# Variance update in pairs, a query-split last group of distance attention, and re-ordered work in angular attention

## The diff under test

- Seams: the new x's variance is worked out for two tiles at once by four tensor-tensor operations, and the first of them (rstd times variance) waits only for rstd. Minus the mean is written before the variance, and ScalarE's centring waits for the variance's semaphore.
- RWKV mix: the second half's keys are activated ahead of the first half's centring; in sublayer 3 the table of the exponential is loaded right after the gates, ahead of the scaling of x, and no longer at the start of sublayer 4.
- Distance attention, last group: its three regions are now: key tiles 3 and 2 against queries 0 to 255 (nothing masked), tiles 1 and 0 (masked), and the rest of tiles 3 and 2 (masked). Context, its copy, and the output projection are done for queries 0 to 255 (near) first, then for 256 to 511 (far).
- Angular attention: the denominators' middle steps are written to PSUM instead of SBUF; the angles of half 0 come ahead of the scaling of x in half 1; the turns of heads 0 and 1 and the copy of heads 0 stand between the last running sums; each projection waits for the weighted sums of its own bank only.

```diff
     def next_variance(self, eng, n, h):
 
-        gp, part, base = self.nc.gpsimd, slice(2 * h, 2 * h + 2), n * HALVES + h
-        eng.wait_ge(self.rstd_ready[0], base + 1)
-        eng.wait_ge(self.cov_ready, 3 * base + 3)
-        for t in tiles_of(h):
-            gp.tensor_scalar(self.grown[:, t:t + 1], self.moments[0][:, t, 1:2], self.rstd[0][:, t:t + 1],
-                             self.cross[:, t:t + 1], ALU.mult, ALU.add).then_inc(self.grow_step, 1)
-        for t in tiles_of(h):
-            eng.wait_ge(self.grow_step, n * TT + t + 1)
-            gp.tensor_scalar(self.x_var[:, t:t + 1], self.grown[:, t:t + 1], self.rstd[0][:, t:t + 1],
-                             self.x_var[:, t:t + 1], ALU.mult, ALU.add).then_inc(self.x_var_ready, 1)
-        eng.wait_ge(self.x_var_ready, 2 * base + 3)
+        gp, part, steps = self.nc.gpsimd, slice(2 * h, 2 * h + 2), 3 * (n * HALVES + h)
+        r, grown = self.rstd[0][:, part], self.grown[:, part]
+        eng.wait_ge(self.rstd_ready[0], n * HALVES + h + 1)
+        gp.tensor_tensor(grown, r, self.moments[0][:, part, 1], ALU.mult).then_inc(self.grow_step, 1)
+        eng.wait_ge(self.cov_ready, 3 * (n * HALVES + h) + 3)
+        eng.wait_ge(self.grow_step, steps + 1)
+        gp.tensor_tensor(grown, grown, self.cross[:, part], ALU.add).then_inc(self.grow_step, 1)
+        eng.wait_ge(self.grow_step, steps + 2)
+        gp.tensor_tensor(grown, grown, r, ALU.mult).then_inc(self.grow_step, 1)
+        eng.wait_ge(self.grow_step, steps + 3)
+        gp.tensor_tensor(self.x_var[:, part], self.x_var[:, part], grown, ALU.add).then_inc(self.x_var_ready, 1)
+        eng.wait_ge(self.x_var_ready, n * HALVES + h + 2)
...
         moments = self.aggregate(eng, 0, h, self.statistics(0, h, source, made))
+        self.minus_means(eng, h, moments)
         self.variance(eng, 0, h, moments)
-        self.minus_means(eng, h, moments)
 
...
             activate_gates(0)
+            activate_keys(1)
             core.centre_on_scalar(eng, n, 0, y_tile, in_psum=False)
-            activate_keys(1)
             activate_gates(1)
+            if n == 3:
+
+                core.preload(eng, ACT.Exp)
             core.norm_x_on_scalar(eng, n + 1, 0)
...
-        REGIONS = [(3,), (2, 0), (1,)]
+        BLOCKS = [[(3, 0, 512)], [(2, 0, 384), (0, 0, 128)], [(1, 0, 256)]]
+        LAST_BLOCKS = [[(3, 0, 256), (2, 0, 256)], [(1, 0, 256), (0, 0, 128)], [(3, 256, 256), (2, 256, 128)]]
+
+        def blocks(r):
+
+            group, j = divmod(r, 3)
+            per_region = LAST_BLOCKS if group == 3 else BLOCKS
+            at = sum(m for region in per_region[:j] for _, _, m in region)
+            found = []
+            for t, first, m in per_region[j]:
+                found.append((t, first, m, at))
+                at += m
+            return found
 
...
             for group in range(4):
-                f, par = divmod(group, 2)
-                for j, (t, m) in enumerate(((3, 1), (2, 2), (1, 1))):
-                    eng.wait_ge(exp_ready, 4 * group + (4 if group < 3 else 4 * j + 4))
-
-                    col = T_COL[t][0] + T_COL[t][1] - P
+
+                diagonal = ((384, 1), (768, 2), (1152, 1)) if group < 3 else ((640, 2), (1024, 2))
+                for j, (col, m) in enumerate(diagonal):
+                    eng.wait_ge(exp_ready, 4 * group + (4 if group < 3 else 4 * j + 8))
...
-            core.preload(eng, ACT.Exp)
...
-            context(0)
+            context("C0", 0, slice(0, T))
             for j in range(3):
                 last_weights(j)
-            context(1)
+            for h, use in enumerate(("C1 near", "C1 far")):
+                context(use, 1, tokens_of(h))
             core.preload(eng, ACT.Sigmoid)
...
-            def context(group, tiles, masks=3):
+            def context(group, tiles, j=None):
 
                 f, par = divmod(group, 2)
-                eng.wait_ge(masked, 3 * group + masks)
-                for t in tiles:
-                    for k in range(4):
-                        mm = te.matmul(psA[0][32 * k:32 * k + 32, 0:T_COL[t][1]], v_pad[:, t, head(f, par, k), :],
-                                       wts[:, group % GROUPS, k, cols(t)], start=t == TT - 1 and par == 0,
-                                       stop=group == 3 and t == 1 or group == 1 and t == 0, skip_group_check=True)
+                if j is None:
+                    eng.wait_ge(masked, 3 * group + 3)
+                elif j == 0:
+                    eng.wait_ge(exp_ready, 4 * group + 4)
+                else:
+                    eng.wait_ge(masked, 3 * group + j)
+                every = [b for i in range(3) if j is None or i == j for b in blocks(3 * group + i)]
+                for tile in tiles:
+                    for t, first, m, at in every:
+                        for k in range(4):
+                            if t == tile:
+                                mm = te.matmul(psA[0][32 * k:32 * k + 32, first:first + m],
+                                               v_pad[:, t, head(f, par, k), :], wts[:, group % GROUPS, k, at:at + m],
+                                               start=t == TT - 1 and par == 0,
+                                               stop=group == 3 or group == 1 and t == 0, skip_group_check=True)
 ...
             after("C0")
             context(2, (3, 2, 1, 0))
-            context(3, (3,), 1)
+            context(3, (3, 2), 0)
+            context(3, (1, 0), 1).then_inc(filled, 1)
             eng.wait_ge(dist_ready, 48)
             output(0, range(TT))
-            context(3, (2, 0), 2)
-            context(3, (1,), 3).then_inc(filled, 1)
-            after("C1")
-            output(1, range(TT))
+            after("C1 near")
+            output(1, tiles_of(0))
+            context(3, (3, 2), 2).then_inc(filled, 1)
+            after("C1 far")
+            output(1, tiles_of(1))
...
+                second_part, total, guarded, inverse = (psQ[h][:, 256 + 2 * H3 * k:256 + 2 * H3 * (k + 1)].rearrange(
+                    "p (t j) -> p t j", t=2) for k in range(4))
                 steps = [
-                    lambda: ve.tensor_tensor(d1[:, half, :], sums[:, :, 0:H3], cos[:, half, 0:H3], ALU.mult),
-                    lambda: ve.tensor_tensor(d2[:, half, :], sums[:, :, H3:2 * H3], sin[:, half, 0:H3], ALU.mult),
-                    lambda: ve.tensor_tensor(d3[:, half, :], d1[:, half, :], d2[:, half, :], ALU.add),
-                    lambda: ve.tensor_scalar_add(d4[:, half, :], d3[:, half, :], 1e-6),
-                    lambda: ve.reciprocal(d1[:, half, :], d4[:, half, :]),
-                    lambda: ve.tensor_tensor(cos_q[:, half, :], cos[:, half, 0:H3], d1[:, half, :], ALU.mult),
-                    lambda: ve.tensor_tensor(sin_q[:, half, :], sin[:, half, 0:H3], d1[:, half, :], ALU.mult),
+                    lambda: ve.tensor_tensor(first_part[:, half, :], sums[:, :, 0:H3], cos[:, half, 0:H3], ALU.mult),
+                    lambda: ve.tensor_tensor(second_part, sums[:, :, H3:2 * H3], sin[:, half, 0:H3], ALU.mult),
+                    lambda: ve.tensor_tensor(total, first_part[:, half, :], second_part, ALU.add),
+                    lambda: ve.tensor_scalar_add(guarded, total, 1e-6),
+                    lambda: ve.reciprocal(inverse, guarded),
+                    lambda: ve.tensor_tensor(cos_q[:, half, :], cos[:, half, 0:H3], inverse, ALU.mult),
+                    lambda: ve.tensor_tensor(sin_q[:, half, :], sin[:, half, 0:H3], inverse, ALU.mult),
                 ]
...
+            def copy_heads(t):
                 if t >= 2:
                     eng.wait_ge(o_psum, t - 1)
                 for k in range(2):
                     eng.wait_ge(headsT_psum, 2 * t + k + 1)
                     nc.scalar.copy(headsT[:, t % 2, 4 * k:4 * k + 4, :], psT[k][:, :]).then_inc(headsT_ready, 1)
+
-            core.copy_turned(eng, n, 0)
-            core.centre_on_scalar(eng, n - 1, 1, last_y, in_psum=False)
-            core.norm_x_on_scalar(eng, n, 1)
-            core.scratch_free(eng, n)
-            eng.wait_ge(core.half_ready, 2)
-            angles(0)
-            core.copy_turned(eng, n, 1)
-            rounded(0)
-            rounded(1)
-            angles(1)
-            for m in range(2, N):
-                rounded(m)
...
+            core.copy_turned(eng, n, 0)
+            core.centre_on_scalar(eng, n - 1, 1, last_y, in_psum=False)
+            core.scratch_free(eng, n)
+            eng.wait_ge(core.half_ready, 2)
+            angles(0)
+            core.norm_x_on_scalar(eng, n, 1)
+            core.copy_turned(eng, n, 1)
+            rounded(0)
+            rounded(1)
+            angles(1)
+            for m in range(2, N - 1):
+                rounded(m)
+            copy_heads(0)
+            rounded(N - 1)
+            for t in range(1, TT):
+                copy_heads(t)
             core.centre_on_scalar(eng, n, 0, y_tile)
...
-                if t == 0:
-                    eng.wait_ge(weighted, 2 * N)
```

(73 more changed lines are left out.)

5 lines of the change are left out of this document (1 added, 4 removed).

## What the kernel has to compute

```python
x = x + _layernorm(_L1_ffn_ref(_layernorm(x, axis=-1), ...), axis=-1)    # sublayer 3, RWKV mix
x = x + _layernorm(_L2_attn_ref(_layernorm(x, axis=-1), ...), axis=-1)   # sublayer 4, distance attention
x = x + _layernorm(_L2_ffn_ref(_layernorm(x, axis=-1), ...), axis=-1)    # sublayer 5, RWKV mix
x = x + _layernorm(_L3_attn_ref(_layernorm(x, axis=-1), ...), axis=-1)   # sublayer 6, angular attention
# distance attention, 16 heads of 16
dist = jnp.maximum(q_norm - 2.0 * qk + jnp.swapaxes(k_norm, -2, -1), 0.0)
scores = jnp.exp(-gamma[None, :, None, None] * SCALE * dist)
scores = jnp.where(mask, scores, 0.0)             # no sum over keys to divide by
out = jnp.einsum('bhst,bhtd->bhsd', scores, vh)
# angular attention, 16 heads, values of 64
cos_KV = jnp.cumsum(cos_k * V, axis=1)
sin_KV = jnp.cumsum(sin_k * V, axis=1)
heads = cos_q * cos_KV + sin_q * sin_KV
denom = cos_q * jnp.cumsum(cos_k, axis=1) + sin_q * jnp.cumsum(sin_k, axis=1) + EPS
heads = heads / denom
```

## Where the time went without the edit

| what | us |
|---|---|
| three timed runs | 368.88, 371.17, 371.37; median 371.17 |
| the profiled execution's own time | 369.44 |
| its span on the slowest core (the eight: 361.7 to 367.7) | 367.7 |
| TensorE busy in the span | 310.1 (84%) |
| VectorE, ScalarE, GpSimd busy | 227.3, 167.0, 137.0 |
| share of the chain that ended last: TensorE, GpSimd, VectorE, issue, ScalarE | 49%, 14%, 12%, 11%, 10% |
| granted TensorE clock, mean of this core | 0.912 |
| last group's exponentials in distance attention, from and busy | 231.81, 6.60 |
| last mask after them (GpSimd), from and busy | 238.47, 0.63 |
| steps 3, 4 and 6 of the second half's denominators (VectorE, L2288, L2289, L2291) | 0.83, 1.18, 1.94 |
| GpSimd idle twice in angular attention, before 297.17 and before 299.45 | 1.68 and 0.99 |

### Profiler output for the unedited kernel

The page is one execution under the profiler, slowest core; times in us unless marked ns, Lnnn a source line. Parts: engine busy times, 40 slices in busy tenths (PEclk is TensorE's granted clock), DMA queues, the critical chain, the costliest instruction groups (busy, mean ns, idle before and its releaser), DMA issues.

```text
span 367.7 us, 5918 instructions; the slowest of 8 cores (361.7 to 367.7 us)
## 1 busy us (share of the span) xinstructions
PE 310.1 (84%) x2262; PEld 230.2 (63%) x2262; DVE 227.3 (62%) x538; ACT 167.0 (45%) x320; POOL 137.0 (37%) x177
## 2 busy tenths in 40 slices
PE   2799889899999998979598868768789968999990
PEld 2477679775477798758365513446547636878780
DVE  5388744839779886664626869552749882240347
ACT  1364267639351255045633573945557221246430
POOL 2300330570964458060630022442335976045011
PEclk9899678989999999987989969996989996999996
DMA  6610029020000000005020000002542000000001
GB/s 181 181 50 4 0 84 254 7 88 0 0 4 2 0 2 4 2 1 137 1 86 2 0 2 0 2 1 67 188 139 91 2 0 1 2 0 0 2 14 43
DMA packets 13888, 15.08 MB, mean 41 GB/s; under 512 B 3490, under 2 KB 12708, under 8 KB 13604
## 3 DMA queue, kind: packets, MB, share of 16 engines
q1 hardware_dynamic: 12704, 14.41, 13.1%
q10 hardware_dynamic: 1156, 0.29, 0.4%
HBM read 14.17 MB, written 0.52 MB: 40 GB/s over the span
## 4 chain that ended last, share of the span: by engine, by line
PE 49%; POOL 14%; DVE 12%; issue 11%; ACT 10%; DMA 2%; ACTq 1%; POOLq 0%; DVEq 0%
POOL l_Bt L1361 4%; PE bank L1064 4%; PE bank L2450 4%; PE bank L2404 3%; PE bank L1072 3%; ACT l_wts L1989 3%; POOL l_tot L1348 2%; PE bank L283 2%; PE bank L2043 2%; PE bank L2111 2%; DMA arena<-l_bo_dram 2%; PE bank L1757 2%; PE bank L900 2%; PE bank L2084 2%; POOL grown L140 2%
## 5 line engine op out<-in xcount | busy, mean ns | idle before, releaser
L248 POOL TENSOR_TENSOR y_rstd<-y_var,minus_half 128x2 f32<-128x2 f32 x14 | 10.9, 778 | 101.2 <-DVE y_var L110 101.2
L1882 DVE TENSOR_SCALAR l_wts<-bank,l_k_norm 128x384 f32<-128x384 f32 (+2 forms) x64 | 30.2, 543 | 8.5 <-PE bank L2096 8.5
L1532 PEld LDWEIGHTS bank<-l_Ct,l_Bt 64*128 64x128 f32 x448 | 25.7, 188 | 4.2 <-issue 2.4
L1532 PE MATMUL bank<-l_Ct,l_Bt 64*128 64x64 f32 x448 | 26.7, 273 | 0.0
L1943 POOL TENSOR_SCALAR_AFFINE_SELECT l_wts<-l_wts 128x512 f32<-128x512 f32 (+1 forms) x12 | 9.2, 790 | 41.6 <-ACT l_wts L1989 38.6
L189 ACT ACTIVATE xn<-x,x_rstd 128x256 f32<-128x256 f32 x26 | 11.8, 500 | 23.4 <-POOL x_rstd L248 22.0
L98 DVE BATCH_NORM_STATS2 y_stats<-bank 128x6 f32<-128x256 f32 x20 | 8.1, 424 | 22.0 <-PE bank L2450 13.2
L1486 PE MATMUL bank<-xnT,arena 128*128 128x512 f32 x48 | 21.5, 596 | 0.0
L1361 POOL TENSOR_TENSOR l_Bt<-l_Bt,l_tot 128x512 f32<-128x512 f32 x12 | 13.4, 1119 | 18.6 <-PE bank L1532 18.6
L2330 POOL TENSOR_TENSOR l_kv_lo<-l_kv,l_kv_hi 128x1024 fp32r<-128x1024 f32 x7 | 16.6, 2372 | 9.4 <-ACT l_kv_hi L2366 9.4
L1262 DVE TENSOR_TENSOR l_Ct<-l_Ct,l_tot 128x512 f32<-128x512 f32 x12 | 15.9, 1322 | 5.6 <-issue 4.8
(11 more groups left out here) (284 smaller groups left out, 822.9 us busy)
## 6 DMA issues: line engine op xcount, KB each, us to landing
arena<-l_W_dram SPq DMA_DIRECT2D x4, 1024.0 KB, 8.4
arena<-l_W_in_dram SPq DMA_DIRECT2D x1, 2056.0 KB, 11.7
arena<-l_W_V_dram SPq DMA_DIRECT2D x1, 1024.0 KB, 6.7
arena<-l_W_O_dram SPq DMA_DIRECT2D x1, 1024.0 KB, 8.5
arena<-l_Wq_dram SPq DMA_DIRECT2D x2, 256.0 KB, 2.8
arena<-l_Wk_dram SPq DMA_DIRECT2D x2, 256.0 KB, 3.5
arena<-l_Wv_dram SPq DMA_DIRECT2D x2, 256.0 KB, 4.2
arena<-l_Wo_dram SPq DMA_DIRECT2D x2, 256.0 KB, 6.2
```

Of the source, the lines that this page charges most:

```text
L1532: mm = te.matmul(level_banks[i % 3][b][:, to:to + DS], Bt[r, p, q * P:(q + 1) * P], late[r], start=True, stop=True, skip_group_check=True)
L1882: ins = ve.tensor_scalar(wts[:, (2 * f + par) % GROUPS, k, cols(t)], core.bank[score_bank[m]][:, T_COL[t][0] - first:T_COL[t][0] - first + ...
```

## Expected

It took waits for GpSimd at seams and in angular attention, plus chain work on ScalarE and TensorE, as the bound. Gains 3.5 + 1.3 + 1.1 + 2.5 + 3.1 = 11.5 us, discounted by 2.5, gave 362 us, range 356.5 to 367.5.

## Measured

Change in run time: -5.0%.

The changed kernel takes 351.68 us, median of five runs (349.29 to 365.14), against 368.88 us for five runs of the kernel before (365.89 to 371.37). The ratio is 0.9504, 95% interval 0.9412 to 0.9597: faster by 17.2 us. In some executions cores of one die or both run at a clearly lower clock and take some per cent more: such executions are left out of every ratio (here 361.81 and 365.14), and such cores (mean clock under 0.915, in the kernels with the change) out of every median over cores. The profiled execution took 351.66 us, its span on the slowest core is 349.9 us.

A forecast was written before the change was run, and what follows sets the result against it.

The forecast's parts named there:

- the last step: End of the sum: 2.5 us discounted from 11.5, for waits behind those removed and lower granted clock in longer TensorE gaps.
- the seams: New x waiting for GpSimd: three pair operations of perhaps 0.3 us replace four; about 0.5 us at seven seams, 3.5.
- the table load: Entry of distance attention: the 1.28 us load leaves the chain for a gap of ScalarE, gaining 1.3 us.
- angular attention: Two gains in this stage: 2.5 us from denominators in PSUM, 3.1 from turns and head copy in TensorE's waits.
- the last group: Distance attention: near part needs two of three regions' exponentials, so statistics begin some 1.1 us earlier despite a 2 us projection.
- the denominators: Angular attention: three steps take 0.19 us each in PSUM, 3.4 less on VectorE; 2.5 comes through GpSimd's bound.
- turns and copies moved into waits: Angular attention, between last running sum and first projection: turns and copy of heads go into TensorE's waits, 3.1 us.
- The clock: TensorE: lower granted clock in longer gaps takes some gain back, part of the 2.5 us discount.
- the discount: 2.5 us taken off the 11.5 us sum, for waits behind those removed and a lower clock.

## Looking back

### Why the prediction was wrong

The forecast was 362 us, within 356.5 to 367.5; the changed kernel takes 351.68 us, against 368.88 before. The sum of the expected gains was 11.5 us, and the work and waits taken off the chain came to some 12.8. What failed was the last step, which took 2.5 us off that sum because of "waits behind those removed and a lower granted clock in longer TensorE gaps". TensorE's idle time got shorter, not longer (48.9 us of the profiled span for 57.6), and the clock gave time instead of taking it. Two smaller steps failed as well: the seams were put too low by 1.5 us, and the table load of 1.3 us gave 0.9 on some cores and nothing on the others. That the sum came out so near is in part luck, as these two cancel.

**The main cause.** The 16.35 us that the median core's span lost are 7.6 us in angular attention, 5.0 in the seams, 1.2 in distance attention, 1.3 in the two RWKV mixes and 1.2 elsewhere. Between cores with the same stretches at half clock the gains are 5.8 us in angular attention, 5.0 in the seams and 2.0 in distance attention, 12.8 in all, and none in the RWKV mix of sublayer 3. The other 3.5 us are TensorE at full clock for longer. With angular attention alone put back the median core spans 6.0 us more, with the variance's operations alone put back 6.9 more, with the last group alone put back 3.2 more (5.2, 7.2 and 2.6 over the cores of all executions).

**Angular attention: right.** Forecast: 2.5 us from the denominators and 3.1 from turns and copies moved into waits. Between cores of equal clock the stage went from 59.0 to 53.2 us, 5.8. With the turns alone put last again it took 2.45 us more. With the whole stage put back it took 5.1 more on cores of equal clock, so that about 2.65 fall to the rest. These are the denominators by GpSimd's rows: the two waits of GpSimd behind them, 1.68 and 0.99 us, are gone in the kernel with the turns last, which has the new denominators. No kernel had them alone. The reason given was also right: the three stretched steps ended 0.04 to 0.05 us after GpSimd's running operation each time, at 0.83, 1.18 and 1.94 us, and take 0.20, 0.20 and 0.19 with their intermediate results in PSUM. The Trainium skill (SBUF — State Buffer, "Who interferes with whom") says that a VectorE instruction with two SBUF inputs contends with a GpSimd instruction that reads SBUF, that one in a two-port mode (which a tensor-scalar operation can enter) contends with GpSimd too, and that the later one is fully blocked. With that the trace agrees, also in that the reciprocal, which has one input, took 0.35 us beside GpSimd's operation in SBUF and 0.37 in PSUM.

**The seams: mechanism right, size off.** Forecast: 0.5 us in each of seven seams, 3.5, from a guess of 0.3 us for a small pair operation. It takes 0.20 to 0.23 us, and six seams gave 4.1 us when only these operations were put back (0.50 to 0.80 each) and 5.0 with all else. The seventh gave nothing: there TensorE still projects the last two tiles when x's reciprocal root is ready, and variance to turn is 6.5 us with either form. It stood in the forecast's count of seven, but its wait did not end last.

**The table load: right on some cores, worth nothing on the others.** Forecast: 1.3 us. The load did leave the chain and the turned half was copied 0.9 us earlier. On cores whose clock was full at the start of distance attention the stage takes 57.7 us with the early load and 58.6 to 58.7 with the load put back, 0.9 us. On cores at half clock there, five of eight in the changed kernel, the projection behind it ran longer, 6.30 us for 16 matmuls against 5.58 with the load put back, and the stage takes 61.3 to 62.2 us against 61.6 to 61.7. Put back together with the keys' order it cost 0.6 us on the median core.

**The last group: right.** Forecast 1.1 us; between cores with the same stretches at half clock it is 1.1 to 1.2 when the group alone is put back.

**The clock: the step that failed.** Time at half clock fell from 52.4 to 35.8 us on the median core, worked out from spans and mean clocks. Between two cores of the kernel before, which run the same program, 23.5 us less at half clock (64.7 against 41.2) go with 6.0 us less span (367.7 against 361.7), so 0.26 us for each; a line through 72 cores of nine other executions of that kernel gives 0.30. For the 16.6 us that makes 4.2 to 5.0, an estimate, and the stages leave 3.5. One place shows the link by itself. In angular attention the cores with a late stretch at half clock need 2.0 us more than those without it in the kernel before and 2.7 more with the stage put back alone; the stretch was there on 10 of these 16 cores, at a wait of TensorE of 2.5 us, and on none of 46 cores of the kernels with the new stage, where TensorE's longest wait there was 0.4 us, or 1.47 with the turns put last. The Trainium skill (TensorE: Matmul & The Clock Gate, "What's actually happening") says that the lower clock is the default and activity is what releases it. With that the trace agrees in this stretch. A wait alone does not settle it, as the other 6 of the 16 cores had the same wait and kept the full clock. A few throw-away matmuls in TensorE's seam gaps, in a kernel with the slower variance operations, brought the time at half clock from 40.7 to 35.5 us and the span from 354.3 to 352.1 in one execution, and the span to 353.9 to 354.1 in three more, so that they show little. Which stretch falls to half clock on which core differed from core to core of one execution, and no run here settles what decides it.

In short, 11.5 us undiscounted would have made 357 to 360 us, depending on which of the medians of before it is taken from (368.88 of five runs or 371.17 of three); the discount made it 362, and the clock's 3.5 us or more, with a larger gain in the seams, made it 351.7.

### What to carry to other kernels

Before a clock penalty is booked, ask whether the change shortens or lengthens TensorE's gaps. This one takes waits off TensorE all over a program and returned 16.35 us for some 12.8 of chain. A step that only starts TensorE sooner (the table load) returned its 0.9 us where the clock was full and nothing where the same matmuls then ran at half clock. Small VectorE steps between SBUF tiles should be looked at beside GpSimd's rows: if each ends when a GpSimd operation ends, a PSUM tile for the intermediate results frees them. A seam counts only where its wait ends last; the seventh here did not, because TensorE was still busy. And when one part of a change is put back, compare each stage between cores whose half-clock stretches lie alike: the median core gave 1.4 us for the last group and nothing for the table load, such cores 1.1 to 1.2 and 0.9.

### What the runs showed of the hardware

- GpSimd's operations on 128x2 take 0.20 to 0.23 us between tensors (L137 to L144) and 0.70 to 0.75 us on average for a power, while the 128x1 form with two columns as scalars took 0.45 us.
- VectorE steps of 128x32 that read SBUF alone took up to 1.75 us beyond their own 0.19 us beside a GpSimd operation, and ended with it. Steps with an input in PSUM took 0.20 us beside the same operations, and so did not wait.
- The same 16 matmuls of 256 columns took 3.69 us at full clock and 6.30 to 6.73 on cores at half clock.
- Angular attention of the changed kernel took 51.5 us from turn to turn on three cores without half clock in it and 53.2 on five with 3.4 us of it.
- The same matmul instructions of one program ran at half clock in different stretches on different cores of one execution: 41.2 us in all on core 3 and 64.7 on core 2 before, which went with spans of 361.7 and 367.7 us.
